# Two-layer attention and expert network, one core: order of two ScalarE steps in the last full round of the second attention

## The chip, the cores and the metric

The kernel runs on one core of one Trainium2 chip. The metric is device time in microseconds. Three runs of the kernel before took 512.03, 515.22 and 512.45 us, so the median is 512.45 us.

## The reference

Input is x, 16 batches of 128 tokens of 128 numbers, and a context of 16 batches of 128 rows of 96 numbers. Four blocks follow each other, each with a layer norm ahead of it and a residual sum behind it. The part that the change touches lies between the third and the fourth:

```
x = x + L0_xattn(layernorm(x), ctx)     # 16 heads of 8
x = x + L0_ffn(layernorm(x))            # top 2 of 8 experts per token
x = x + L1_xattn(layernorm(x), ctx)     # 16 heads of 64, 124 keys; softmax apart over 4 more keys
x = x + L1_ffn(layernorm(x))            # expert choice

# L1_xattn, for each batch and head
p = softmax(q @ k.T * 64 ** -0.5);  out = p @ v  (+ the same over the 4 keys)
y = out @ Wo + bo + lora(out)

# L1_ffn: in each batch of 128 tokens each of 16 experts picks 32
probs = softmax(router(h), over tokens);  weights, index = top_k(probs, 32)
inputs = h[index]
expert = (silu(inputs @ w1) * (inputs @ w2)) @ w3 * weights
output = scatter-add of expert to the tokens
```

All of it is float32.

## The kernel before, in words

Each engine has its own program, written out by hand; the engines meet only at semaphores. An engine takes its instructions in the order of its program, so an instruction that waits holds up all that stand behind it.

The second attention is a loop of rounds, `round1(b)` for b from -1 to 16, one such function for each engine. In round b the scores of batch b are made and turned into powers, while batch t = b - 1 goes through transposition, values and projection, and batch f = b + 1 gets its queries, keys and values. Round 15 is the last in which there is a batch b; round 16 only finishes batch 15. The score matrix of a batch has 16 heads in four quarters of four heads; quarter n lies in PSUM bank n.

For each quarter of batch b the order is: TensorE makes the scores (`scores`, L1529), VectorE takes the maxima and the scores of the four extra keys (`shifted`, L778 to L781), ScalarE makes the powers with their sums (`powers`, L1169, four heads of 128x124), VectorE inverts the sums (`summed`, L795), GpSimd multiplies (`norm`, L504), and one round later TensorE transposes (`turn`, L1540), VectorE or ScalarE copies the transposed quarter to SBUF (`turned`, L789 on VectorE; L1192 on ScalarE for quarters 1 and 3 of the last two batches), and TensorE multiplies with the values (`outputs`, L1570). ScalarE copies the outputs (`outputs`, L1182), and TensorE projects them (L1742).

The last block needs, for each batch, the columns of the tokens that the experts picked. Half of the batches (0 to 7) are gathered during rounds 15 and 16. For batch n:

- TensorE `tell(n)` (L1620) spreads the picked positions over a PSUM bank;
- VectorE `onehot(n)` (L888) compares that bank with the token number and writes a one-hot matrix into one of two buffers;
- TensorE `gather(n)` (L1630, L1631) multiplies the normalized tokens with it, into the same bank;
- ScalarE `gathered(n)` (L1219) copies that bank to SBUF and counts up the semaphore `G.xg`.

The banks of the first batches are bank 7 for n = 0 and 2, bank 6 for n = 1 and 3. So `tell(2)` may write bank 7 only when `gathered(0)` has read it, and `tell(3)` bank 6 only after `gathered(1)`. In round 15 TensorE's order behind the scores is:

```
turn(t, 2);  gather(0);  tell(1, turned(t, 1) done)
turn(t, 3);  gather(1);  tell(2, G.xg, 1)
outputs(t, 0)
gather(2);  tell(3, G.xg, 2)
outputs(t, 1)
gather(3);  tell(4, powers of quarter 0);  tell(5, powers of quarter 1)
projection of t   (waits for both output copies and for G.xg, 3)
```

VectorE's order in round 15 behind the third quarter is: `onehot(1)`, `shifted(b, 3)`, `onehot(2)`, `summed(b, 1)`, `onehot(3)`, `summed(b, 2)`, `summed(b, 3)`, the normalization of the four extra keys (L800 to L804), `onehot(4)`. ScalarE's order behind `powers(b, 2)` is: `gathered(0)`, `powers(b, 3)`, `turned(t, 3)`, `gathered(1)`, the powers of the extra keys (L1259), `outputs(t, 0)`, `gathered(2)`, `outputs(t, 1)`, `gathered(3)`. GpSimd makes the four `norm` steps of the batch. SyncE's queue issues the last expert weights only when the last projection is done.

After round 16 come 32 expert steps, in which TensorE runs `inner` (L1813) and `outer` (L1822) of one expert after another, and the sums over experts (L1829).

Of the kernel before, what the change touches and what calls it, by code (L numbers as in the profile page):

```python
# [44 lines left out]
def there(b):  # L45
    return not isinstance(b, int) or 0 <= b < B
# [6 lines left out]
def build_program(nc, T, out):  # L53

    with ExitStack() as ctx:
# [15 lines left out]
        def blocks(b_, rows=128):  # L71
            return b_[0:rows, :].rearrange("p (g n) -> p g n", g=CH)
# [229 lines left out]
        def head_of(b):  # L302

            return {-1: 1, 1: 2, 5: 3}.get(b)
# [53 lines left out]
        def got_in(b):  # L358

            return FIRST_GATHERED[b] if b < HB else 2 + b % 2  # L360
# [713 lines left out]
        def _(act):  # L1074
# [38 lines left out]
            def head_turned(j, got_x):  # L1113

                act.wait_ge(F.tr, j + 1)
                after(act, F.yb, 4 * (j - 1))
                act.activation(xT0[:, 4 * (j % 2):4 * (j % 2) + 4, :], blocks(got_x), ACT.Copy).then_inc(F.xT, 1)

            def head_powers(j):

                act.wait_ge(F.step, HEAD_STEPS * j + 3)
                act.activation(ew[:, :, :], ew[:, :, :], ACT.Exp).then_inc(F.ex, 1)

            def weighted(g, got_y):

                act.wait_ge(F.ya, g + 1)
                act.wait_ge(F.step, HEAD_STEPS * (g // 4 + 1))
                after(act, F.x_new, g - 1)
                for e in range(E0 // 2):
                    ins = act.activation(ys[:, g % 2, e, :], blocks(got_y)[:, e, :], ACT.Copy, scale=ffn_w[:, g % 8, e:e + 1])  # L1130
                ins.then_inc(F.ys0, 1)
# [19 lines left out]
            def take(s):  # L1151

                act.wait_ge(W.made, s + 1)
                got_w = bank[FOLD_BANK[s]]
                if s < 4:
                    w, n = (wk1, wv1)[s // 2], s % 2
                    to, got_w = w[0:C, 512 * n:512 * n + 512], got_w[0:C, :]
                elif s == 6:
                    to, got_w = ipa_kT[:, :, :, :], got_w[:, :].rearrange("p (c b j) -> p c b j", c=8, b=B)
                else:  # L1160
                    to, got_w = ipa_v[:, 512 * (s - 7):512 * (s - 7) + 512], got_w[0:B * IPA, :]
                act.activation(to, got_w, ACT.Copy).then_inc(W.taken, 1)

            def powers(b, n):

                act.wait_ge(Z.maxed, CH * b + n + 1)
                for c in range(CH):
                    h = CH * n + c
                    ins = act.activation(p1[:, b % 2, n, c, 0:ORG], blocks(bank[n])[:, c, 0:ORG], ACT.Exp,  # L1169
                                         bias=negmax1[:, b % 2, h:h + 1], accum_out=sums1[:, b % 2, h:h + 1])  # L1170
                ins.then_inc(Z.exp, 1)

            def queries(f, n):

                act.wait_ge(Z.q, 2 * f + n + 1)
                act.activation(q1T[:, f % 2, 4 * n:4 * n + 4, :], blocks(bank[5 - n]), ACT.Copy,  # L1176
                               scale=D1 ** -0.5).then_inc(Z.q_sb, 1)

            def outputs(t, n):

                act.wait_ge(Z.o, 2 * t + n + 1)
                act.activation(o1T[:, 4 * n:4 * n + 4, :], blocks(bank[5 - n]), ACT.Copy).then_inc(Z.o_sb, 1)  # L1182

            def values(f, n):

                act.wait_ge(Z.v, 2 * f + n + 1)
                act.activation(v1[0:ORG, f % 2, 512 * n:512 * n + 512], bank[5 + n][0:ORG, :], ACT.Copy).then_inc(Z.v_sb, 1)

            def turned(t, n):

                act.wait_ge(Z.turned, CH * t + n + 1)
                act.activation(p1T[:, CH * n:CH * n + CH, :], blocks(bank[(4, 6, 5, 4)[n]]), ACT.Copy).then_inc(Z.p_odd, 1)  # L1192

            def inputs(b):

                act.wait_ge(Z.tr, b + 1)
                act.activation(xT[:, b % 2, :], bank[7][:, 0:128], ACT.Copy).then_inc(Z.xT, 1)

            def route_turned(g):

                act.wait_ge(R.tr, g + 1)
                after(act, R.hid, g - 1)
                act.activation(xT4s[g % 2][:, :, :], blocks(bank[7 if g < 2 else 2 * (g - 2)]), ACT.Copy).then_inc(R.xT, 1)

            def route_tanh(g):

                act.wait_ge(R.hid, g + 1)
                after(act, R.h, g)
                act.activation(tanhs4[:, :, :], blocks(bank[7 if g < 2 else 2 * (g - 2)]), ACT.Tanh, scale=0.5).then_inc(R.th, 1)

            def route_powers(h, got_l):

                act.wait_ge(R.max, h + 1)
                act.activation(probs[:, h, :], got_l[:, 0:128], ACT.Exp, bias=ex_max[:, h, :]).then_inc(R.ex, 1)

            def gathered(b):

                act.wait_ge(G.got, b + 1)
                act.activation(xgT[b // HB][:, b % HB, :, :], bank[got_in(b)][:, :].rearrange("p (e s) -> p e s", e=E1), ACT.Copy)\  # L1219
                    .then_inc(G.xg, 1)  # L1220

            def round1(b):
                f, t, g = b + 1, b - 1, b + 4
                if head_of(b):
                    head_turned(head_of(b), bank[7])
                if there(b):
                    powers(b, 0)
                if b == 12:
                    route_turned(0)
                if b == 13:  # L1230
                    route_tanh(1)
                if there(f):
                    queries(f, 0)
                if there(b):
                    powers(b, 1)
                if b == 15:
                    turned(t, 1)
                if there(f):
                    queries(f, 1)
                if b == 12:  # L1240
                    route_tanh(0)
                if there(g):
                    weighted(g, bank[7])
                if there(b):
                    powers(b, 2)
                if b == 15:
                    gathered(0)
                if there(b):
                    powers(b, 3)
                if b == 15:  # L1250
                    turned(t, 3)
                    gathered(1)
                if b == B:
                    gathered(4)
                    turned(t, 1)
                    gathered(5)
                    turned(t, 3)
                if there(b):
                    act.activation(ipa_s[:, b % 2, :, :], ipa_s[:, b % 2, :, :], ACT.Exp).then_inc(Z.ipa_exp, 1)  # L1259
                if head_of(b):  # L1260
                    head_powers(head_of(b))
                if there(t):
                    outputs(t, 0)
                if b == 12:
                    route_turned(1)
                if b == 13:
                    route_powers(0, bank[7])
                if b == 15:
                    gathered(2)
                if b == B:  # L1270
                    gathered(6)
                if b == -1:
                    take(6)
                if there(f):
                    act.wait_ge(Z.k1, f + 1)
                    act.activation(k1T[:, f % 2, 4:8, 0:ORG], bank[6][:, 0:4 * ORG].rearrange("p (c n) -> p c n", c=4), ACT.Copy)\
                        .then_inc(Z.k1_sb, 1)
                if b == -1:
                    take(7)
                    take(8)  # L1280
                if there(t):
                    outputs(t, 1)
                if b == 15:
                    gathered(3)
                if b == B:
                    gathered(7)
                if there(b + 2):
                    inputs(b + 2)
                if there(f):
                    values(f, 0)  # L1290
                    values(f, 1)
# [22 lines left out]
            for b in range(-1, B + 1):  # L1314
                round1(b)
# [584 lines left out]
```

## Time and profile before

| what | value |
|---|---|
| runs | 512.03, 515.22, 512.45 us |
| median | 512.45 us |
| profiled execution | 515.36 us |
| its span, first to last instruction | 513.5 us |
| mean granted TensorE clock | 0.996 |
| TensorE matmuls busy | 484.3 us, 94% of the span |
| ScalarE busy | 288.3 us, 56% |
| VectorE busy | 357.6 us, 70% |
| GpSimd busy | 234.9 us, 46% |

The profile is of one execution. Its own time is 1.86 us longer than its span, and it is one of the longer executions: 2.91 us above the median of the runs. Round 15 lies at about 373 to 387 us of the span, and the change touches about 4 us of it.

### The profile page before, as it was taken

The numbers are of one execution on the slowest core, as the hardware profiler recorded it, in microseconds if no ns is written. First come the engines' busy times: TensorE is split into PE (matmuls) and PEld (weight loads), VectorE is DVE, ScalarE is ACT, GpSimd is POOL, SyncE is SP. The second block draws the span as 40 slices with busy tenths as digits, with TensorE's granted clock in tenths as the row PEclk, the third lists the DMA queues.
The fourth block names the chain that finished last, engine by engine and source line by source line (L and its number), as shares of the span: only waits on it lengthen the run. The fifth ranks groups of instructions, "written<-read, shape, count | busy, mean of one in ns | idle before, by whom it ended". The sixth has DMA issues, their size and how long they took to land.

```text
span 513.5 us, 13588 instructions
## 1 busy us (share of the span) xinstructions
PE 484.3 (94%) x5109; PEld 379.7 (74%) x5113; DVE 357.6 (70%) x1008; ACT 288.3 (56%) x984; POOL 234.9 (46%) x331
## 2 busy tenths in 40 slices
PE   3799999999999999999999999899989999999996
PEld 2557676756667777877878877778757898899995
DVE  5778889766676876657865757657976879635553
ACT  3265655554377776667666677556774544513332
POOL 4753545126364446556456653433421891090440
PEclk9999999999899999999999999999999999999999
DMA  8810000000001001110000000022100300000001
GB/s 231 199 35 4 3 3 3 3 1 8 4 0 33 6 29 34 34 33 25 11 3 3 3 3 1 1 64 65 48 17 9 118 0 1 2 20 25 1 2 42
DMA packets 21872, 14.48 MB, mean 28 GB/s; under 512 B 5928, under 2 KB 21136, under 8 KB 21808
## 3 DMA queue, kind: packets, MB, share of 16 engines
q1 hardware_dynamic: 20704, 13.31, 9.5%
q8 instruction: 42, 0.69, 0.6%
q10 hardware_dynamic: 1104, 0.30, 0.3%
q14 instruction: 22, 0.18, 0.1%
HBM read 12.30 MB, written 1.05 MB: 26 GB/s over the span
## 4 chain that ended last, share of the span: by engine, by line
PE 79%; DVE 13%; ACT 2%; issue 2%; DMA 2%; ACTq 1%; DVEq 0%
PE bank L1813 9%; PE bank L1742 6%; PE bank L1822 5%; PE bank L1570 5%; PE bank L1577 5%; PE bank L1529 5%; PE bank L1557 5%; PE bank L1393 5%; PE bank L1482 5%; PE bank L1549 4%; PE bank L1540 4%; PE bank L1378 3%; PE bank L1829 3%; DVE work L789 2%; DVE negmax L779 2%
## 5 line engine op out<-in xcount | busy, mean ns | idle before, releaser
L1169 ACT ACTIVATE work<-bank,negmax 128x124 f32<-128x124 f32 x256 | 90.0, 387 | 54.0 <-DVE ipa_s L781 53.9
L504 POOL TENSOR_TENSOR work<-work,rsum 128x496 f32<-128x496 f32 x64 | 64.1, 1012 | 122.8 <-DVE rsum L795 122.8
L539 POOL TENSOR_SCALAR work<-work,slot 128x128 f32<-128x128 f32 x64 | 50.2, 799 | 44.7 <-DVE slot L870 25.8
L1169 ACT ACTIVATION_READ_ACCUMULATOR work<-bank,negmax 128x1 f32 x256 | 58.9, 230 | 0.0
L1813 PE MATMUL bank<-work 128*128 128x256 f32 x224 | 53.4, 381 | 0.0
L1321 ACT ACTIVATE work<-bank 128x256 f32<-128x256 f32 x64 | 24.5, 383 | 40.9 <-PE bank L1813 30.4
L1032 DVE SCALAR_TENSOR_TENSOR work<-work,bank 128x256 f32<-128x256 f32 x64 | 26.8, 419 | 28.7 <-ACT work L1321 28.5
L487 POOL TENSOR_TENSOR work<-work 128x512 f32<-128x512 f32 (+2 forms) x48 | 39.2, 818 | 12.1 <-DVE work L751 9.6
L312 DVE TENSOR_TENSOR x_all<-bank,x_all 128x128 f32<-128x128 f32 x16 | 4.7, 291 | 56.9 <-PE bank L1742 54.8
L1813 PEld LDWEIGHTS bank<-work 128*128 128x128 f32 x224 | 40.3, 190 | 4.7 <-DVE work L1035 0.2
L438 POOL TENSOR_TENSOR rstd<-veps,minus_half 128x1 f32<-128x1 f32 (+3 forms) x28 | 21.2, 755 | 47.2 <-DVE veps L581 47.1
L779 DVE TENSOR_REDUCE negmax<-bank 128x4 f32<-128x496 f32 x64 | 42.4, 662 | 0.0
L1529 PEld LDWEIGHTS bank<-work 64*128 64x128 f32 x512 | 31.5, 189 | 13.9 <-ACT work L1176 7.6
L635 DVE TENSOR_REDUCE work<-bank 128x8 bf16<-128x1024 f32 x32 | 39.1, 1221 | 3.4 <-PE bank L1363 2.7
L789 DVE COPY work<-bank 128x512 f32<-128x512 f32 x60 | 40.7, 678 | 0.0
L1540 PE MATMUL bank<-ident,work 128*128 128x128 f32 x256 | 40.1, 279 | 0.1
L1529 PE MATMUL bank<-work 64*128 64x128 f32 x512 | 37.7, 287 | 1.1 <-issue 1.1
L1549 PE MATMUL bank<-xT,work 128*128 128x128 f32 x256 | 35.3, 283 | 2.6 <-DVE work L789 2.5
L1109 ACT ACTIVATE work<-bank 128x1024 f32<-128x1024 f32 x32 | 31.0, 1021 | 11.7 <-PE bank L1378 11.7
L1570 PEld LDWEIGHTS bank<-work 128*64 128x64 f32 x512 | 27.7, 136 | 12.8 <-issue 8.0
L1742 PEld LDWEIGHTS bank<-work 128*128 128x128 f32 x256 | 31.0, 191 | 7.4 <-ACT work L1182 5.4
L1570 PE MATMUL bank<-work 128*64 128x128 f32 x512 | 32.9, 277 | 3.0 <-DVE work L789 1.8
(199 smaller groups left out, 1103.2 us busy)
## 6 DMA issues: line engine op xcount, KB each, us to landing
work<-in_L_ffn_w_dram SPq DMA_DIRECT2D x42, 128.0 KB, 2.3
x_all<-in_x_dram SPq DMA_DIRECT2D x4, 256.0 KB, 5.3
out_dram<-x_all SPq DMA_DIRECT2D x4, 256.0 KB, 2.5
ctx_all<-in_ctx_dram SPq DMA_DIRECT2D x4, 192.0 KB, 6.2
ctx_all<-in_L_ffn_w_dram SPq DMA_DIRECT2D x6, 128.0 KB, 2.4
work<-in_L_xattn_Wq_dram SPq DMA_DIRECT2D x1, 512.0 KB, 6.2
work<-in_L_xattn_Wo_dram SPq DMA_DIRECT2D x1, 512.0 KB, 7.0
work<-in_L_ffn_We_dram SPq DMA_DIRECT2D x1, 512.0 KB, 6.0
```

Of the source, the lines that this page charges most:

```text
L487: pool.tensor_tensor(y[:, 0:half, :], y[:, 0:half, :], y[:, half:2 * half, :], ALU.add).then_inc(F.sum, 1)
L504: pool.tensor_tensor(part, part, rsum1[:, b % 2, CH * n:CH * n + CH].unsqueeze(2).broadcast_to((128, CH, ORG)), ALU.mult).then_inc(Z.norm, 1)
L539: ins = pool.tensor_scalar(ohw_of(e)[:, k, :], count[:, :], slot[:, h, 0, k, e % E1:e % E1 + 1], slot[:, h, 1, k, e % E1:e % E1 + 1], ALU. ...
L779: dve.tensor_reduce(negmax1[:, b % 2, part], got_s[:, :, 0:ORG], X, ALU.max, negate=True)
L789: dve.tensor_copy(p1T[:, CH * n:CH * n + CH, :], blocks(bank[(4, 6, 5, 4)[n]])).then_inc(Z.p_sb, 1)
L1169: ins = act.activation(p1[:, b % 2, n, c, 0:ORG], blocks(bank[n])[:, c, 0:ORG], ACT.Exp, bias=negmax1[:, b % 2, h:h + 1], accum_out=sums1[ ...
L1529: mm = pe.matmul(blocks(bank[2 * half + odd])[:, c, :], q1T[rows, b % 2, CH * half + c, :], k1T[rows, b % 2, CH * half + c, :], start=True ...
L1540: mm = pe.transpose(blocks(bank[(4, 6, 5, 4)[n]])[:, c, :], p1[:, t % 2, n, c, :], ident[:, :])
L1549: mm = pe.matmul(blocks(bank[5 - n])[:, c, :], wq1[:, part], xT[:, f % 2, :], start=True, stop=True)
L1570: mm = pe.matmul(blocks(bank[5 - n])[D1 * odd:D1 * odd + D1, c, :], v1[:, t % 2, D1 * h:D1 * h + D1], p1T[:, CH * (2 * n + odd) + c, :], s ...
L1742: mm = pe.matmul(bank[7][:, 0:D], o1T[:, c, :], wo1[:, c, :], start=(c == 0), stop=(c == 7))
L1813: mm = pe.matmul(halves(bank[4 + c])[:, n, :], up_weights(e, n, c), xgT[e // E1][:, :, e % E1, :], start=True, stop=True)
```

## The change

In round 15, ScalarE makes the powers of quarter 3 directly behind those of quarter 2, and the copy `gathered(0)` follows them. No instruction is added or removed, and no other engine's program is edited.

```diff
                 if there(b):
                     powers(b, 2)
-                if b == 15:
-                    gathered(0)
                 if there(b):
                     powers(b, 3)
                 if b == 15:
+                    gathered(0)
                     turned(t, 3)
                     gathered(1)
```

## Rows read from the trace of the kernel before

**Rows 1.** The page, busy time, share of the span and instructions of an engine:

```profile
PE 484.3 (94%) x5109; PEld 379.7 (74%) x5113; DVE 357.6 (70%) x1008; ACT 288.3 (56%) x984; POOL 234.9 (46%) x331
```

**Rows 2.** Chain of waits, 370 to 400 us: start, length, what it was:

```profile
380.26 0.17 DVE ipa_s L781
...
380.46 1.49 ACT work L1169 x8
...
382.44 0.49 ACT work L1219
382.93 0.44 issue
```

**Rows 3.** Timeline of ScalarE: start, length, line, tiles, count, [idle before, releaser]:

```profile
379.57 0.67 ACT L1219 ACTIVATE work<-bank 128x512 f32<-128x512 f32 x1
380.46 0.36 ACT L1169 ACTIVATE work<-bank,negmax 128x124 f32<-128x124 f32 x1 [0.22 <-DVE ipa_s L781]
...
381.83 0.61 ACT L1192 ACTIVATE work<-bank 128x512 f32<-128x512 f32 x1
382.31 0.62 ACT L1219 ACTIVATE work<-bank 128x512 f32<-128x512 f32 x1
...
384.51 0.60 ACT L1182 ACTIVATE work<-bank 128x512 f32<-128x512 f32 x1 [0.47 <-PE bank L1570]
```

**Rows 4.** Timeline of the TensorE matmuls, 370 to 400 us, same columns:

```profile
378.51 0.38 PE L1620 MATMUL bank<-work,b_pick 128*128 128x512 bf16 x1 [0.75 <-ACT work L1192]
...
379.74 0.50 PE L1630 MATMUL bank<-oh,xn_hi 128*128 128x512 f32 x1 [0.41 <-DVE oh L888]
...
380.38 0.38 PE L1620 MATMUL bank<-work,b_pick 128*128 128x512 bf16 x1
380.69 1.09 PE L1570 MATMUL bank<-work 128*64 128x128 f32 x16
381.71 0.50 PE L1630 MATMUL bank<-oh,xn_hi 128*128 128x512 f32 x1
...
383.37 1.09 PE L1570 MATMUL bank<-work 128*64 128x128 f32 x16 [0.92 <-ACT work L1219]
...
385.41 1.95 PE L1742 MATMUL bank<-work 128*128 128x128 f32 x16
387.20 0.60 PE L1540 MATMUL bank<-ident,work 128*128 128x128 f32 x4
```

**Rows 5.** Timeline of the TensorE weight loads, 375 to 397 us:

```profile
383.04 0.10 PEld L1620 LDWEIGHTS bank<-work,b_pick 128*128 128x128 bf16 x1 [1.03 <-issue]
```

**Rows 6.** Timeline of VectorE, 370 to 400 us:

```profile
380.80 0.75 DVE L888 TENSOR_SCALAR oh<-bank,tok 128x512 fp32r<-128x512 f32 x1 [0.38 <-PE bank L1620]
...
384.81 0.69 DVE L804 TENSOR_TENSOR work<-ipa_s,ipa_sum 128x64 f32<-128x64 f32 x1
```

**Rows 7.** Timeline of GpSimd, 365 to 410 us:

```profile
384.39 1.99 POOL L504 TENSOR_TENSOR work<-work,rsum 128x496 f32<-128x496 f32 x2 [1.67 <-DVE rsum L795]
```

**Rows 8.** Waits of TensorE after 385.5 us: total, times, longest:

```profile
PE bank L1620 <- DVE work L857: 0.5, 1, 0.5
PE bank L1829 <- ACT work L1328: 0.5, 1, 0.5
PE bank L1630 <- DVE oh L888: 0.3, 1, 0.3
```

**Rows 9.** Timeline of the TensorE matmuls, 126 to 156 us:

```profile
137.39 1.71 PE L1529 MATMUL bank<-work 64*128 64x128 f32 x16 [1.06 <-issue]
```

**Rows 10.** Windows: length, busy time by engine, granted clock, DMA share, GB/s:

```profile
136.00:138.00 2.00, 0.94 (x12) 0.78 (x13) 1.29 (x3) 0.00 (x0) 1.76 (x6) 0.96 0.01 4
138.00:140.00 2.00, 2.00 (x15) 1.78 (x13) 0.93 (x5) 0.06 (x1) 0.44 (x2) 0.50 0.03 8
140.00:142.00 2.00, 2.00 (x15) 2.00 (x14) 1.15 (x5) 2.00 (x10) 0.28 (x1) 0.69 0.00 0
```

**Rows 11.** Windows around the change, same columns:

```profile
381.00:384.00 3.00, 2.08 (x30) 1.56 (x27) 1.15 (x3) 3.00 (x11) 1.01 (x1) 1.00 0.03 5
```

## The prediction

> **What bounds the kernel now.** I read the page first, for the busy shares: TensorE's matmuls fill 94% of the span [rows 1], so time is lost or won mainly where TensorE stands still. The chain of waits, read next for the stretch of round 15, shows one such place: the end of the kernel goes back over VectorE's last `shifted` of the round (380.26 us), the powers of quarter 3 on ScalarE, the copy of the second gathered batch (382.44 us), and 0.44 us until TensorE moves on [rows 2]. The reader is to see that in these 3 us ScalarE, not TensorE, sets the pace.
>
> The timelines say what each engine stood for there. ScalarE copies the first gathered batch at 379.57, then stands idle for 0.22 us **until VectorE's `shifted` of quarter 3 is done**, and begins the powers at 380.46 [rows 3]. TensorE's `tell(2)` begins at 380.38 [rows 4], 0.14 us after that copy ended (379.57 + 0.67 = 380.24), the outputs of batch 14 follow at 380.69, `gather(2)` at 381.71, and then there is an idle stretch of 0.92 us ahead of the second outputs at 383.37 [rows 4]. The releaser shown is the copy of line 1219, which the outputs do not need. The instruction that needs it is `tell(3)`, whose matmul record is missing; its weights were loaded at 383.04 [rows 5], 0.11 us after the second gathered copy ended (382.31 + 0.62 = 382.93) [rows 3].
>
> **The change, part by part.** Nothing is removed or added: one ScalarE copy changes places with four powers.
>
> *The powers of quarter 3.* They do not start earlier. What they waited for was VectorE at 380.43 (380.26 + 0.17) [rows 2], and the VectorE steps ahead of that one wait for nothing that the copy releases. So ScalarE trades a copy within its waiting time for waiting: its idle time ahead of the powers grows from 0.22 to some 0.7 us. Gain: 0. They still take 380.46 to 381.83 = 1.37 us [rows 3].
>
> *The first gathered copy.* It now starts at 381.83, where a copy of the same shape took 0.61 us [rows 3], and ends at 382.44 in place of 380.24: **2.20 us later**. The steps behind it on ScalarE (`turned(t, 3)`, `gathered(1)`, the powers of the extra keys) each start 0.48 us later (382.31 - 381.83), so `gathered(1)` ends at 383.41.
>
> *The wait it lengthens.* `tell(2)` must wait for that copy, since it writes bank 7, which the copy reads. With the same 0.14 us of latency it starts at 382.58, not 380.38. It stands in TensorE's program ahead of the first outputs, though their inputs are ready, so they wait behind it: 382.58 + 0.31 (380.69 - 380.38) = 382.89. `gather(2)` follows after 1.02 us (381.71 - 380.69), at 383.91. Its one-hot matrix is no later than that: VectorE starts it 0.42 us after `tell(2)` (380.80 - 380.38) and takes 0.75 us [rows 4, 6], so it is there at 383.75.
>
> *What is given back.* `tell(3)` comes 0.64 us behind the start of `gather(2)`, as `tell(2)` did behind `gather(1)` (380.38 - 379.74) [rows 4]: at 384.55. `gathered(1)` has been done since 383.41, so the old wait is gone, and what it cost comes back: without it `tell(3)` would have stood at 381.71 + 0.64 = 382.35, and it stood at about 383.06 (its weights were loaded at 383.04 [rows 5]), so 0.71 us. The second outputs start at 384.55 + 0.31 = 384.86 in place of 383.37. **Net: 1.49 us.**
>
> *Behind it.* ScalarE copies the second outputs 1.14 us after their start (384.51 - 383.37), the projection starts 0.90 us later (385.41 - 384.51) [rows 3, 4]: 386.90, again 1.49 us late. The third gathered copy, which the projection also needs, has its data by about 384.65 (383.91 plus the 0.74 us that two such matmuls took) and ends before 385.5. VectorE's later one-hots, `summed` and the normalization of the extra keys (it ended at 384.81 + 0.69 = 385.50 [rows 6]) and GpSimd's last two `norm` steps (done at 386.38 [rows 7]) slide by the same 1.5 us, because `onehot(3)` stands ahead of them and waits for `tell(3)`; I cost this at nothing, since the first transposition that needs them, at 387.20 [rows 4], slides too. Were that cover gone, a late `norm` would delay the transpositions of quarters 2 and 3, which come after 387.20. No DMA is moved past.
>
> *Nothing later absorbs it.* After 385.5 us TensorE waits three times, 1.3 us in all, each time for VectorE or ScalarE steps that hang on its own earlier work [rows 8]; none is released by a clock or a transfer that would stay where it is.
>
> *The sum.* The profiled execution took 515.36 us (513.5 of span and 1.86 around it): by it, 515.36 + 1.49 = 516.85. It lies 2.91 us above the median of the runs, so against the median the sum is 512.45 + 1.49 = **513.9 us**.
>
> *Bounds.* From below: ScalarE could at the earliest go straight from the powers of quarter 2 into those of quarter 3 at 379.57. Then the copy ends at 379.57 + 1.37 + 0.61 = 381.55, `tell(2)` is at 381.69, and `tell(3)` at 381.69 + 0.31 + 1.02 + 0.64 = 383.66, against 383.06 before: +0.6 us. A gain is excluded, because `tell(2)` already stood right behind `gather(1)`, and no route lets the copy end before 380.24. From above: all 2.20 us, if the 0.71 are not given back. I take 1.49, which the rows of this very stretch make; only its later half leans on an order that the trace does not show.
>
> **The rivals.**
>
> *Nothing is lost (at or near 512.5).* Here the copy's lateness is caught by a wait already there, or VectorE lets the powers start early and the loss is 0.6 us: 512.5 to 513.0. For it: TensorE had a wait of 0.92 us right behind [rows 4], which covers part. Against it: the new delay of 2.20 us lies ahead of that wait and is larger, and the idle time that ended with VectorE's step [rows 3] shows that the powers could not start sooner. Chance 0.12.
>
> *The clock falls (slower).* TensorE now stands from about 380.5 to 382.6 us, 2.1 us, after idle times of 0.75 and 0.41 us [rows 4]. [...] Against it: with the 0.92 us of idle time in 381 to 384 us the granted clock stayed at 1.00 [rows 11]. If it falls here, the late copy costs 1.49 + up to 1.70 = 3.19 us: 515.6. [...] Chance 0.18. [...]
>
> *The change as costed (513.9).* Chance 0.70.
>
> **How the numbers follow.** The forecast is 513.9 us, the likeliest case. Three runs of one kernel spread from 0.42 below to 2.77 above their median. Low: the lesser loss, 513.0, less 0.4 = 512.6. High: 515.6 with the clock, or the forecast with a median out of the upper runs, 513.9 + 2.77 = 516.7; I take 516.5. A measurement of this kernel can tell about 1%, some 5.1 us, from no change. No case here reaches that: faster 0.01 (excluded by the order, left for what I overlook), slower 0.04 (a long fall of the clock together with upper runs), within 1% 0.95.
>
> **What would show it.** In the profile after: the powers of quarter 3 starting as before behind VectorE's step, with a longer idle time on ScalarE; the first gathered copy behind them; on TensorE one idle stretch of about 2 us ahead of `tell(2)`, released by line 1219, and none ahead of the second outputs; from the start of the powers of quarter 3 to the projection 6.4 us in place of 4.95 (385.41 - 380.46); the granted clock at 1.00 throughout round 15. The prediction is wrong if the powers start earlier, if the first outputs run ahead of `tell(2)`, if the idle stretch ahead of the second outputs is still there, or if the later work does not slide with the projection.

## The result

The changed kernel took 515.66 us (median of 20 runs, 513.91 to 518.48), the kernel before 512.69 us (median of 20, 511.33 to 515.66). The ratio is 1.0050, 95% interval 1.0035 to 1.0066: slower by 2.6 us (1.8 to 3.4); the two medians lie 2.97 us apart. The forecast was 513.9 us, 1.5 us slower. That loss lies below the interval; the time lies in the stated range, and it is that of the rival in which the clock falls (515.6).

The profile after is of an execution of 515.79 us with a span of 514.1 us. Set beside the 513.5 us of before that looks like 0.6 us, and it misleads: the code ahead of the change, which is the same, took another time in each execution. The first gather of round 15 began at 377.03 us before and at 374.52 us after. From there on the two can be compared. From the first gather to the projection it took 385.41 - 377.03 = 8.38 us before and 385.92 - 374.52 = **11.40 us** after; from the projection to the end 513.5 - 385.41 = 128.1 us before and 514.1 - 385.92 = 128.2 us after. The whole difference, 3.0 us, lies between the first gather and the projection.

ScalarE's timeline after, in that stretch (columns as in [rows 3]):

```profile
377.96 0.36 ACT L1169 ACTIVATE work<-bank,negmax 128x124 f32<-128x124 f32 x1 [0.70 <-DVE ipa_s L781]
...
379.33 0.61 ACT L1219 ACTIVATE work<-bank 128x512 f32<-128x512 f32 x1
379.81 0.62 ACT L1192 ACTIVATE work<-bank 128x512 f32<-128x512 f32 x1
380.28 0.63 ACT L1219 ACTIVATE work<-bank 128x512 f32<-128x512 f32 x1
```

The powers of quarter 3 still wait for VectorE, now for 0.70 us in place of 0.22, and the three copies follow them at steps of 0.48 us. The timeline of TensorE's matmuls after, and its weight loads:

```profile
374.52 0.50 PE L1629 MATMUL bank<-oh,xn_hi 128*128 128x512 f32 x1 [0.19 <-DVE oh L888]
...
377.23 0.50 PE L1629 MATMUL bank<-oh,xn_hi 128*128 128x512 f32 x1 [0.41 <-DVE oh L888]
...
380.08 0.38 PE L1619 MATMUL bank<-work,b_pick 128*128 128x512 bf16 x1 [2.11 <-ACT work L1219]
380.39 1.09 PE L1569 MATMUL bank<-work 128*64 128x128 f32 x16
381.41 0.79 PE L1629 MATMUL bank<-oh,xn_hi 128*128 128x512 f32 x1
...
383.01 1.96 PE L1569 MATMUL bank<-work 128*64 128x128 f32 x16 [0.38 <-issue]
...
385.92 1.95 PE L1741 MATMUL bank<-work 128*128 128x128 f32 x16
```

```profile
382.43 0.15 PEld L1619 LDWEIGHTS bank<-work,b_pick 128*128 128x128 bf16 x1 [0.52 <-issue]
```

The third tell, `tell(2)`, waits 2.11 us for the copy of line 1219. The fourth does not wait for its copy any more: its weights were loaded at 382.43, and that copy ended at 380.28 + 0.63 = 380.91. But behind the third tell the same work takes longer than in [rows 4]: the first multiplication of the third gather (381.41) 0.79 us instead of 0.50, the second outputs (383.01) 1.96 us instead of 1.09. The windows of this stretch (columns as in [rows 10]) say why:

```profile
378.00:380.00 2.00, 0.00 (x0) 0.00 (x0) 0.00 (x0) 2.00 (x10) 0.00 (x0) 1.00 0.00 0
380.00:382.00 2.00, 1.92 (x18) 1.45 (x19) 0.84 (x2) 1.53 (x4) 0.59 (x1) 0.85 0.03 8
382.00:384.00 2.00, 1.62 (x12) 1.14 (x13) 0.88 (x4) 0.72 (x2) 0.42 (x1) 0.50 0.00 0
384.00:386.00 2.00, 2.00 (x15) 1.26 (x12) 1.15 (x5) 0.92 (x2) 1.97 (x2) 0.79 0.00 0
```

The number behind the five busy times is the granted clock: 1.00, 0.85, 0.50, 0.79. TensorE's clock fell to 0.50 of full speed at the end of 380 to 382 us and rose again within 384 to 386 us (by windows of 0.25 us it was 0.83 in 381.25 to 381.50, 0.50 from there to 384.75, 0.84 to 385.00, then 1.00). The waits of TensorE behind the projection are those of [rows 8], in the same sizes:

```profile
PE bank L1619 <- DVE work L857: 0.5, 1, 0.5
PE bank L1828 <- ACT work L1327: 0.5, 1, 0.5
PE bank L1629 <- DVE oh L888: 0.3, 1, 0.3
```

### The profile page after: what moved, and what is told of

It reads as the page before. It is cut to its first block, busy times and chain, and to the rows that moved or that the text cites. A ratio compares the mean times of both kernels' runs of the same rounds, so it can differ in the third digit from the quotient of the medians.

```text
span 514.1 us, 13588 instructions
## 1 busy us (share of the span) xinstructions
PE 484.3 (94%) x5109; PEld 379.6 (74%) x5113; DVE 359.0 (70%) x1008; ACT 288.9 (56%) x984; POOL 235.3 (46%) x331
## 3 DMA queue, kind: packets, MB, share of 16 engines
HBM read 12.30 MB, written 1.05 MB: 26 GB/s over the span
## 4 chain that ended last, share of the span: by engine, by line
PE 78%; DVE 14%; issue 3%; ACT 2%; DMA 1%; POOL 1%; SPq 0%; DVEq 0%; POOLq 0%
PE bank L1812 9%; PE bank L1741 6%; PE bank L1569 6%; PE bank L1821 5%; PE bank L1576 5%; PE bank L1556 5%; PE bank L1528 5%; PE bank L1392 5%; PE bank L1481 5%; PE bank L1548 5%; PE bank L1539 4%; PE bank L1828 3%; PE bank L1377 3%; DVE work L789 2%; DVE negmax L779 2%
```

## The experiments

The theory: the late copy costs 1.5 us by the order of TensorE's program, and the idle stretch that it makes lets the clock fall, which costs another 1.5 us. The rivals: the fall of the clock comes in any case and costs nothing, the outputs queued behind the tell are what costs, or the powers set the pace. The measure for each is the time from the first gather to the projection in its profile, since the time ahead of it scatters by 4.4 us over the twelve profiles (the first gather at 372.61 to 377.03 us), while from the projection to the end all of them took 128.07 to 128.20 us.

| kernel | first gather to projection, us | against before, us | granted clock there | ratio of times to before, 95% interval |
|---|---|---|---|---|
| before | 8.38 | | 1.00 | |
| changed | 11.40 | +3.02 | falls to 0.50 | 1.0050 (1.0035 to 1.0066) |
| changed, again | 11.36 | +2.98 | falls to 0.50 | 1.0046 (1.0028 to 1.0064) |
| changed, third and fourth profile | 11.37, 11.37 | +2.99 | falls to 0.50 in both | single runs |
| changed, 4 extra multiplications | 10.98 | +2.60 | 1.00 | 1.0060 (1.0039 to 1.0082) |
| changed, 2 extra | 9.83 | +1.45 | 1.00 | 1.0012 (0.9991 to 1.0033) |
| changed, 1 extra | 9.82 | +1.44 | 1.00 | 1.0031 (1.0006 to 1.0056) |
| changed, outputs ahead of the tell | 9.72 | +1.34 | 1.00 | 1.0033 (1.0014 to 1.0053) |
| copy amid the powers | 9.14 | +0.76 | 1.00 | 1.0009 (0.9989 to 1.0028) |
| copies first | 7.62 | -0.76 | 1.00 | 1.0000 (0.9980 to 1.0020) |
| all copies first | 7.24 | -1.14 | 1.00 | 0.9973 (0.9956 to 0.9990) |

**Extra work in the idle stretch, four pieces.** In TensorE's program of the changed kernel:

```diff
                     gather(1)
+                    pe.wait_ge(Z.exp, CH * 15 + 1)
+                    for c in range(4):
+                        pe.matmul(bank[0][:, :], ident[:, :], wq1[:, 0:512], start=True, stop=True)
                     tell(2, G.xg, 1)
```

> The changed kernel, and TensorE makes four extra 128x512 multiplications into bank 0 (free at that point) between the second gather and the third tell, about 1.7 us by the 0.43 us that such a multiplication took, so inside the idle stretch of 2.11 us. Their result is not used. Theory (the late copy costs 1.5 us by TensorE's order, and the clock that falls after the idle stretch another 1.5 us): the third tell starts no later, the granted clock stays at 1.00 in the 6 us behind it, from the start of the powers of quarter 3 to the projection it takes 6.4 us instead of 7.96, and the kernel is 1.5 us faster than the changed one, 1.5 us slower than before. Rival (the fall of the clock is not what costs): 7.9 us again and 2.6 to 3 us slower than before.

The added wait is for the powers of quarter 0 in this round, which read bank 0 and are long done here. The clock held, but the pieces were mis-sized: each is two matmuls that start 0.43 us apart. The timeline of TensorE:

```profile
380.13 3.60 PE L1694 MATMUL bank<-work,ident 128*128 128x512 f32 x8
383.56 0.38 PE L1619 MATMUL bank<-work,b_pick 128*128 128x512 bf16 x1
...
387.83 1.95 PE L1744 MATMUL bank<-work 128*128 128x128 f32 x16
```

The eight hold TensorE until 383.56, so the third tell comes late by their doing, and the run time (ratio 1.0060) is no better than that of the changed kernel, where 1.5 us less had been expected. Still, from that tell to the projection it took 387.83 - 383.56 = 4.27 us, against 385.92 - 380.08 = 5.84 us in the changed kernel: 1.57 us for the clock.

**Two pieces, and one.** The same edit with `range(2)` and `range(1)`.

> The changed kernel with two extra multiplications in the idle stretch ahead of the third tell, not four: each took 0.83 us, so two (1.67 us) end inside the 2.11 us. Their result is not used. Theory: the third tell stands where it stands in the changed kernel, the granted clock stays at 1.00, and from the start of the first gather to the projection it takes 9.8 to 9.9 us (8.38 before, 11.40 in the changed kernel): 1.45 us slower than before, 1.55 us faster than the changed kernel. Rival (the fall of the clock is not what costs): 11.4 us.

> The changed kernel with one extra multiplication (0.83 us, result not used) in the idle stretch ahead of the third tell, so 1.3 us of it stay idle. If the clock falls by how long the idle stretch is and not by its mere presence, it holds here as with the copy in the middle of the powers (1.42 us idle, clock 1.00), and it takes 9.8 to 9.9 us from the first gather to the projection. If any wait on the late copy lets it fall: 11.4 us.

TensorE's timeline with two pieces, and two windows (the clock stands behind the five busy times):

```profile
373.94 0.50 PE L1629 MATMUL bank<-oh,xn_hi 128*128 128x512 f32 x1 [0.19 <-DVE oh L888]
...
377.23 1.88 PE L1694 MATMUL bank<-work,ident 128*128 128x512 f32 x4
379.50 0.38 PE L1619 MATMUL bank<-work,b_pick 128*128 128x512 bf16 x1 [0.39 <-ACT work L1219]
...
381.73 1.09 PE L1569 MATMUL bank<-work 128*64 128x128 f32 x16 [0.16 <-issue]
...
383.77 1.95 PE L1744 MATMUL bank<-work 128*128 128x128 f32 x16
```

```profile
380.00:382.00 2.00, 1.84 (x23) 1.33 (x22) 0.92 (x3) 1.47 (x4) 1.01 (x1) 1.00 0.03 8
382.00:384.00 2.00, 2.00 (x23) 1.41 (x20) 1.93 (x7) 1.28 (x3) 1.25 (x2) 1.00 0.00 0
```

The pieces end inside the stretch, 0.39 us of waiting for the copy are left, and all behind it runs at full clock. It took 9.83 us: the rest of the loss, 1.45 us, is the price of the order alone, and 11.40 - 9.83 = 1.57 us that of the clock. One piece gave the same; its tell, and the window behind it:

```profile
380.59 0.38 PE L1619 MATMUL bank<-work,b_pick 128*128 128x512 bf16 x1 [1.25 <-ACT work L1219]
```

```profile
381.00:383.00 2.00, 1.84 (x22) 1.32 (x25) 0.91 (x3) 1.47 (x4) 1.01 (x1) 1.00 0.04 8
```

With 1.25 us of waiting left it took 9.82 us with the clock at 1.00, so a wait on the late copy does not always bring the clock down. A piece takes 2.11 - 1.25 = 0.86 us of the stretch, not the 0.83 put there.

The run times agree in sign and show no more than that: on the same chip the ratio is 1.0012 with two pieces and 1.0031 with one, against 1.0046 for the changed kernel. These differences are about as large as the intervals, so the price of the clock rests on the profiles.

**The changed kernel again**, as it is, in three more profiles.

> The changed kernel once more, as it is, for a second look and a time beside these. [...] If the fall depends on the execution: 9.85 us and a clock of 1.00, and a time between 1.5 and 3.0 us above before.

> The changed kernel unchanged, a third look. If the clock falls behind the 2.1 us of idle time in every execution: 11.4 us from the first gather to the projection. If it depends on the execution: 9.85 us in some looks.

> The changed kernel unchanged, a fourth look, with the same two outcomes: 11.4 us from the first gather to the projection where the clock falls, 9.85 us where it holds.

The third tell and the projection in these, from TensorE's timelines, each with the window of 2 us that has the lowest clock:

```profile
380.62 0.38 PE L1619 MATMUL bank<-work,b_pick 128*128 128x512 bf16 x1 [2.11 <-ACT work L1219]
...
386.43 1.95 PE L1741 MATMUL bank<-work 128*128 128x128 f32 x16
```

```profile
382.00:384.00 2.00, 1.62 (x8) 0.81 (x7) 0.04 (x1) 1.09 (x2) 0.96 (x1) 0.50 0.00 0
```

```profile
381.07 0.38 PE L1619 MATMUL bank<-work,b_pick 128*128 128x512 bf16 x1 [2.11 <-ACT work L1219]
...
386.89 1.95 PE L1741 MATMUL bank<-work 128*128 128x128 f32 x16
```

```profile
384.00:386.00 2.00, 2.00 (x17) 1.67 (x18) 1.92 (x6) 0.23 (x2) 1.10 (x2) 0.50 0.00 0
```

```profile
379.20 0.38 PE L1619 MATMUL bank<-work,b_pick 128*128 128x512 bf16 x1 [2.11 <-ACT work L1219]
...
385.01 1.95 PE L1741 MATMUL bank<-work 128*128 128x128 f32 x16
```

```profile
380.00:382.00 2.00, 2.00 (x14) 1.37 (x11) 0.45 (x2) 0.77 (x3) 1.01 (x1) 0.50 0.04 8
```

The idle stretch is 2.11 us in each, and in all four profiles the clock fell, 0.5 to 1.5 us behind its end by windows of 0.1 us, and 11.36 to 11.40 us were taken. So 3.0 us is what the profiles show; the run times of 2.6 us (1.8 to 3.4) and, the second time, 0.46% or 2.4 us (1.4 to 3.3) hold it in their intervals. Whether some executions without a profile keep the clock stays open.

**Outputs ahead of the tell.** In the changed kernel, TensorE's `tell(2)` moves:

```diff
                 if b == 15:
                     gather(1)
-                    tell(2, G.xg, 1)
...
                 if there(t):
                     outputs(t, 0, *p_copied(t, 2))
+                if b == 15:
+                    tell(2, G.xg, 1)
```

> The changed kernel, with TensorE making the first outputs of batch 14 ahead of the third tell instead of behind it. Theory: the outputs fill 1.0 us of the idle stretch, 1.1 us stay idle; the third gather then waits for its one-hot matrix and starts about 0.1 us earlier than in the changed kernel. If 1.1 us of idle time keep the clock: 1.4 us slower than before. If the clock falls all the same: 2.6 to 3 us slower. Rival (the outputs queued behind the tell are what costs): the loss of 1.5 us shrinks to under 0.5 us.

```profile
375.99 1.09 PE L1569 MATMUL bank<-work 128*64 128x128 f32 x16
379.39 0.50 PE L1629 MATMUL bank<-oh,xn_hi 128*128 128x512 f32 x1 [2.31 <-DVE oh L888]
...
382.33 1.95 PE L1742 MATMUL bank<-work 128*128 128x128 f32 x16
```

```profile
378.14 0.10 PEld L1619 LDWEIGHTS bank<-work,b_pick 128*128 128x128 bf16 x1 [1.30 <-issue]
```

The idle stretch is filled by the outputs at 375.99, and the tell's weights are loaded at 378.14 (its matmul record is missing, and lies within the 2.31 us shown as idle). The third gather waits for its one-hot matrix. The gain against the changed kernel with full clock is 9.83 - 9.72 = 0.11 us, as expected: the chain copy, tell, one-hot, gather is as long as the way over the outputs. The granted clock was 1.00 here. The rival falls: the outputs behind the tell cost nearly nothing by themselves.

**Half the move.** `gathered(0)` stands between the second and the third of the four powers of quarter 3:

```diff
                 for c in range(CH):
+                    if b == 15 and n == 3 and c == 2:
+                        gathered(0)
...
-                if b == 15:
-                    gathered(0)
                 if there(b):
                     powers(b, 3)
```

> Half the move: the first gathered copy stands in the middle of the four powers of quarter 3. Theory: the copy ends 1.5 us later than before instead of 2.2, the idle stretch ahead of the third tell is 1.4 us instead of 2.1, the projection is 0.8 us later than before if the clock holds (0.8 us slower), about 2.3 us later if it falls. Rival (any place behind the start of the powers costs the same): as the changed kernel, 2.6 to 3 us slower than before.

```profile
378.88 0.38 PE L1620 MATMUL bank<-work,b_pick 128*128 128x512 bf16 x1 [1.42 <-ACT work L1221]
...
383.15 1.95 PE L1742 MATMUL bank<-work 128*128 128x128 f32 x16
```

The tell waits 1.42 us, the loss is 0.76 us, and the clock is 1.00. So the loss follows how late the copy is: 0.7 us later again at the end of the powers, 0.7 us more loss (1.45), and there the clock comes on top. From the tell to the projection it took 383.15 - 378.88 = 4.27 us, as with the pieces: without any extra work, the stretch at full clock is as long.

**The opposite move.** From the kernel before:

```diff
                 if b == 15:
                     gathered(0)
+                    turned(t, 3)
+                    gathered(1)
                 if there(b):
                     powers(b, 3)
-                if b == 15:
-                    turned(t, 3)
-                    gathered(1)
```

> The opposite move: ScalarE makes the first gathered copy, the copy of the transposed quarter 3 of batch 14 and the second gathered copy ahead of the powers of quarter 3. Theory (what sets the pace is when the gathered copies end, not the powers): the second gathered copy ends at about 381.1 in place of 382.9, the fourth tell follows the third gather without a wait, the idle stretch of 0.92 us is gone, the kernel is 0.7 us faster than before. Rival (the powers of quarter 3 set the pace): they start 0.6 us later and the kernel is 0.6 us slower than before.

ScalarE's second gathered copy and the first of the powers behind it, then TensorE's second outputs and the projection:

```profile
378.85 0.69 ACT L1219 ACTIVATE work<-bank 128x512 f32<-128x512 f32 x1
379.33 0.46 ACT L1169 ACTIVATE work<-bank,negmax 128x124 f32<-128x124 f32 x1
```

```profile
380.94 1.09 PE L1569 MATMUL bank<-work 128*64 128x128 f32 x16 [0.16 <-issue]
...
382.98 1.95 PE L1741 MATMUL bank<-work 128*128 128x128 f32 x16
```

The wait of 0.92 us [rows 4] ahead of the second outputs is down to 0.16 us, and the stretch is 0.76 us shorter, though the powers of quarter 3 start 0.54 us later against the first gather (379.33 - 375.36 = 3.97 us behind it, 380.46 - 377.03 = 3.43 before). The run times can't tell 0.76 us (ratio 1.0000, 0.9980 to 1.0020); it is the profile that shows it.

**All copies as early as their data.** On top of the last edit, `turned(t, 1)` goes ahead of `powers(b, 1)` and `gathered(0)` ahead of `powers(b, 2)`:

```diff
+                if b == 15:
+                    turned(t, 1)
                 if there(b):
                     powers(b, 1)
-                if b == 15:
-                    turned(t, 1)
...
+                if b == 15:
+                    gathered(0)
                 if there(b):
                     powers(b, 2)
                 if b == 15:
-                    gathered(0)
                     turned(t, 3)
                     gathered(1)
```

> The kernel before, with each copy for the gathered batches made as soon as its data is there: the transposed quarter 1 ahead of the powers of quarter 1, the first gathered copy ahead of the powers of quarter 2, the transposed quarter 3 and the second gathered copy ahead of the powers of quarter 3. Theory (the copies set the pace): from the first gather to the projection 7.0 us in place of 8.38 (7.62 with the last two copies alone), 1.4 us faster than before. Rival (the powers, now up to 0.5 us later, become the bound): no faster than 7.6 us.

```profile
374.76 0.50 PE L1630 MATMUL bank<-oh,xn_hi 128*128 128x512 f32 x1 [0.19 <-ACT work L1192]
...
379.63 1.09 PE L1570 MATMUL bank<-work 128*64 128x128 f32 x16 [0.16 <-issue]
...
382.00 2.05 PE L1742 MATMUL bank<-work 128*128 128x128 f32 x16 [0.16 <-ACT work L1182]
```

```profile
381.20 0.74 ACT L1182 ACTIVATE work<-bank 128x512 f32<-128x512 f32 x1
```

7.24 us, 1.14 less than before, and not quite the 7.0 expected. The second outputs are done at 379.63 + 1.09 = 380.72, but ScalarE, which made the powers of quarter 3 later, comes to their copy only at 381.20, and the projection waits 0.16 us for it. So here the powers begin to press from the other side, as the rival had it, in small. It has the lowest ratio of all, and the only interval that lies below 1: 511.88 us against 513.58 us on its chip, ratio 0.9973 (0.9956 to 0.9990).

## Why the prediction was right or wrong

*The powers of quarter 3 do not start earlier.* Right: they wait for VectorE as before, 0.70 us as put there.

*The copy ends later, and the tell waits for it.* Right to 0.01 us: the tell stands 5.56 us behind the first gather (380.08 - 374.52), put at 5.55 (382.58 - 377.03), after an idle stretch of 2.11 us released by line 1219.

*What is given back, and the net of the order, 1.49 us.* Right: 1.45 us with two pieces of extra work and 1.44 with one, where the clock held. That the third gather is ready by either way at nearly the same time is shown by the outputs moved ahead of the tell (0.11 us).

*Nothing later absorbs it.* Right: from the projection to the end 128.07 to 128.20 us in every kernel.

*The clock.* Here the prediction failed. It named the fall, its place and its price (up to 1.70 us; from the third tell to the projection the four profiles took 5.81 to 5.84 us, against 4.27 at full clock, so it measured 1.54 to 1.57), and gave it a chance of 0.18. No run shows the 1.70 us as a price: they are the clock missing in the three windows of [rows 10], 0.04 x 2 + 0.50 x 2 + 0.31 x 2, behind another stretch; in round 15, 1.72 us were missing and 1.57 were lost. The argument against it was that the clock had stayed at 1.00 with the idle time of 0.92 us [rows 11]. That compared the new stretch of 2.11 us with a stretch of less than half its length, while the only idle stretch of over 1 us that stood in its rows had been followed by the fall (1.06 us, then 0.96, 0.50 and 0.69) [rows 9, 10]. The rows shown spoke more for it than against it. The length of a stretch does not settle it, though: the trace of before also has an idle stretch of 1.15 us behind which the clock stayed at 1.00 (a row of TensorE's timeline, and the window behind it):

```profile
121.81 0.63 PE L1470 MATMUL bank<-ident,work 128*128 128x128 f32 x4 [1.15 <-ACT xT L1197]
```

```profile
122.00:124.00 2.00, 2.00 (x20) 2.00 (x18) 1.86 (x6) 1.19 (x2) 1.92 (x3) 1.00 0.00 0
```

And the execution has a part in it. The stretch of [rows 9] was 1.05 or 1.06 us long in all twelve profiles, behind the same code: the clock fell behind it in seven of them and stayed at 1.00 in five. Behind the stretch just shown, 1.15 to 1.30 us long, it fell in two of the twelve. One of the five, the kernel with one extra multiplication, to be set beside [rows 9, 10]:

```profile
136.85 1.16 PE L1528 MATMUL bank<-work 64*128 64x128 f32 x16 [1.06 <-issue]
```

```profile
138.00:140.00 2.00, 2.00 (x18) 2.00 (x18) 1.58 (x6) 1.11 (x7) 0.00 (x0) 1.00 0.00 0
```

So the two sides were nearer to even than 0.18 says, with the new stretch longer than either, and one trace could not tell how often a stretch is followed by a fall. In round 15 the clock fell in all four profiles of the changed kernel and in none of the five with a filled or shorter stretch there (1.42, 1.25 and 0.39 us of waiting, four extra multiplications, the outputs moved ahead); each of these five has a single profile, so what holds is the contrast of all five with the four, and no limit in us.

*The time.* 1.49 + 1.55 = 3.0 us on 512.45 is 515.5; 515.66 was measured. The likeliest case was therefore off by the clock's term, and the price of that rival, 515.6, held. That it was met to 0.1 us is partly luck: the sum started from a median of three runs, and the runs of one kernel spread over more than 4 us. That no case passes 1% also held.

*Signs named beforehand.* All of them came but the clock, and with it the length: from the start of the powers of quarter 3 to the projection it took 385.92 - 377.96 = 7.96 us, not 6.4; with two pieces of extra work 383.77 - 377.38 = 6.39.

## What to carry to other kernels

A copy that empties a bank goes ahead of work that nobody waits for yet, and above all it may stand in a time in which its engine waits anyway: there it was free (ScalarE then waited 0.22 us for VectorE, and 0.70 us with the copy moved behind the powers). When a change opens an idle stretch on TensorE, look for the longest such stretches that the trace already has and read the granted clock behind them, in more than one profile, before the stretch is priced at its length alone; here the clock doubled the price (1.45 us where it held, 3.02 where it fell). And where runs scatter by more than the effect, measure from a fixed point of the program to another within the profile, not from its start.

## What was not expected of the hardware

An idle stretch of 2.11 us, with two short ones of 0.75 to 0.76 and 0.41 us ahead of it, was followed by a fall of the granted clock from 1.00 to 0.50 in four of four profiles. A stretch of 1.05 to 1.06 us, behind the same code each time, was so in seven profiles of twelve: with nothing changed there, the clock fell in some executions and not in others. By the windows of the changed kernel, 0.15 x 2 + 0.50 x 2 + 0.21 x 2 = 1.72 us of full-rate time were missing, of which 1.57 us reached the end. With one useless multiplication of 0.86 us in the stretch the clock stayed at 1.00, in the one profile taken of it. Each extra multiplication of float32 operands of 128x512 was recorded as two matmuls (eight for the four pieces), 0.43 us from start to start.
